# An attention and mixture-of-experts block: new instruction orders, split first loads, two banks for the last unit

## The edit

Four parts.

1. First loads. x of the first half was one transfer on SyncE's queue; now its two tiles go one on each queue, as the first load of each. `first` (conditioning column and the first modulation weights) and `proj` (projection weights and biases) are cut by partition, one half on each queue. The first half of `trig` moves from ScalarE's queue to SyncE's, behind `proj`.
2. The last unit's down product writes its two tiles to two banks and signals each one, instead of one bank and one signal.
3. `work_orders()` gets new durations for many steps, a new term `SETTLE` (time between a step and the next one that needs it on the same engine), and a last step `end` on VectorE.
4. The table `FAVOUR` is new. Parts 3 and 4 change the order of all engines, the banks and the number of `keep_warm` matmuls, but no operation of the computation.

```diff
         def _(sp):
-            sp.dma_start(xt[:, 0:HN, :], rows[:, 0:HN, :]).then_inc(x_loaded[0], 16)
-            sp.dma_start(proj_sb[:, :], proj_in).then_inc(proj_loaded, 16)
+            sp.dma_start(xt[:, 0:1, :], rows[:, 0:1, :]).then_inc(x_loaded[0], 16)
+            sp.dma_start(first_sb[0:P // 2, :], first_in[0:P // 2, :]).then_inc(first_loaded, 16)
+            sp.dma_start(proj_sb[0:P // 2, :], proj_in[0:P // 2, :]).then_inc(proj_loaded, 16)
+            sp.dma_start(trig_sb[:, :, half(0)], trig[:, :, half(0)]).then_inc(trig_loaded[0], 16)
...
         def _(act):
-            act.dma_start(first_sb[:, :], first_in).then_inc(first_loaded, 16)
-            act.dma_start(trig_sb[:, :, half(0)], trig[:, :, half(0)]).then_inc(trig_loaded[0], 16)
+            act.dma_start(xt[:, 1:HN, :], x.rearrange("(n p) e -> p n e", p=P)[:, 1:HN, :]).then_inc(x_loaded[0], 16)
+            act.dma_start(first_sb[P // 2:P, :], first_in[P // 2:P, :]).then_inc(first_loaded, 16)
+            act.dma_start(proj_sb[P // 2:P, :], proj_in[P // 2:P, :]).then_inc(proj_loaded, 16)
...
             n = HALVES * NF - 1
             dve.wait_ge(pool_sum, n)
-            dve.wait_ge(pe_down, n + 1)
             for t in range(HN):
-                cols = slice(t * P, (t + 1) * P)
-                v.scalar_tensor_tensor(out=xn[:, HN + t, :], in0=bank("down", n)[:, cols], scalar=comb[:, HN + t, NE - 1:NE],
+                dve.wait_ge(pe_last, t + 1)
+                v.scalar_tensor_tensor(out=xn[:, HN + t, :], in0=last_down(t), scalar=comb[:, HN + t, NE - 1:NE],
...
                 for t in range(HN):
-                    last = mm(bank("down", n)[:, P * t:P * (t + 1)], hid[:, n % BUFFERS, P * t:P * (t + 1)], wd_gb[:, n % NF, :], start=True, stop=True)
-                last.then_inc(pe_down, 1)
+                    dst = last_down(t) if n == HALVES * NF - 1 else bank("down", n)[:, P * t:P * (t + 1)]
+                    last = mm(dst, hid[:, n % BUFFERS, P * t:P * (t + 1)], wd_gb[:, n % NF, :], start=True, stop=True)
+                    if n == HALVES * NF - 1:
+                        last.then_inc(pe_last, 1)
+                if n < HALVES * NF - 1:
+                    last.then_inc(pe_down, 1)
...
+SETTLE = dict(pe=0, act=90, dve=150, pool=60, sp=0)
...
 FAVOUR = {
-    ("attend", 0): 2000, ("attend", 1): 3000, ("ckv", 0): -41750, ("ckv", 1): 11750, ("col", 0): -40250, ("col", 1): 250,
+    ("attend", 0): 25250, ("attend", 1): 7750, ("ckv", 0): 37500, ("col", 0): 15000, ("col", 1): 8000, ("epilogue", 0): 2500,
...
-        at = add("dve", 1000 if h == 0 else 900, ("stats", h), at=(3900, 10000)[h])
-        at = add("dve", 1400, ("rstd", h), at)
-        at = add("dve", 580, ("normed", h), at)
+        at = add("dve", (1060, 950)[h], ("stats", h), at=(3600, 10000)[h])
+        at = add("dve", (1250, 1400)[h], ("rstd", h), at)
+        at = add("dve", 520, ("normed", h), at)
...
-        at = add("dve", 1700, ("x1", h), pe, wo, empties=pe)
+        at = add("dve", 1850, ("x1", h), pe, wo, empties=pe)
         for i in range(2):
-            at = add("dve", (620, 470)[i], ("root", h, i), at)
+            at = add("dve", ((1000, 560), (1050, 760))[h][i], ("root", h, i), at)
...
-        at = add("dve", 710, ("scores", h), read[h])
-        at = add("dve", 470, ("highest", h), at)
-        routed[h] = add("dve", 750, ("combine", h), at)
+        at = add("dve", 950, ("scores", h), read[h])
+        at = add("dve", 690, ("highest", h), at)
+        routed[h] = add("dve", (850, 1200)[h], ("combine", h), at)
...
-            summed.append(add("pool", 690, ("sum", n), weighed[n], normed[h]))
+            summed.append(add("pool", 730, ("sum", n), weighed[n], normed[h]))
+
+    ends = add("dve", 700, ("end",), downs[-1], summed[-1])
...
-            at = max([free[eng] + switch, soonest[key]] + [end[a] + LATENCY[eng] * (a[0] != eng) for a in needs[key]])
+            at = max([free[eng] + switch, soonest[key]] + [end[a] + (SETTLE[eng] if a[0] == eng else LATENCY[eng]) for a in needs[key]])
```

More of the change, by code:

```diff
@@ L177, in adaln_block @@
         pe_gu, act_th, dve_p, dve_hid = sem("pe_gu"), sem("act_th"), sem("dve_p"), sem("dve_hid")
-        pe_down, act_ye, pool_sum, dve_out = sem("pe_down"), sem("act_ye"), sem("pool_sum"), sem("dve_out")
+        pe_down, pe_last, act_ye, pool_sum, dve_out = sem("pe_down"), sem("pe_last"), sem("act_ye"), sem("pool_sum"), sem("dve_out")
         block = ctx.enter_context(nc.Block())
@@ L202, in two_banks, with last_down @@
             return banks[:, a:b + 1:b - a, :]
+        def last_down(t):
+            return banks[:, bank_of["down", HALVES * NF - 1][t], 0:P]
         def half(h):
@@ L340, in gated_output @@
                 pool.wait_ge(pe_xT, HALVES)
-                pool.wait_ge(x_loaded[0], 16)
+                pool.wait_ge(x_loaded[0], 32)
                 pool.wait_ge(x_loaded[1], 16)
@@ L417, in _ @@
             act.activation(identr[:, :], ident[:, :], ACT.Copy).then_inc(act_const, 1)
-            act.wait_ge(first_loaded, 16)
+            act.wait_ge(first_loaded, 32)
             act.activation(cs_cols[:, :], first_sb[:, FIRST_C:FIRST_C + 1].broadcast_to([P, P]), ACT.Silu).then_inc(act_cs, 1)
@@ L761, in _ @@
                 if step[0] == "stats":
-                    dve.wait_ge(x_loaded[step[1]], 16)
+                    dve.wait_ge(x_loaded[step[1]], (32, 16)[step[1]])
                     norm_stats(xt, half_tiles(step[1]), *ln1[step[1]])
@@ L835, in _ @@
             wait(act_cs, 1)
-            wait(first_loaded, 16)
+            wait(first_loaded, 32)
             for m in range(2):
@@ L848, in project @@
             def project(h, k):
-                wait(proj_loaded, 16)
+                wait(proj_loaded, 32)
                 wait(hT_done[h], 1)
@@ L1063 @@
 FAVOUR = {
-    ("attend", 0): 2000, ("attend", 1): 3000, ("ckv", 0): -41750, ("ckv", 1): 11750, ("col", 0): -40250, ("col", 1): 250,
[L1065 to L1069, removed]
+    ("attend", 0): 25250, ("attend", 1): 7750, ("ckv", 0): 37500, ("col", 0): 15000, ("col", 1): 8000, ("epilogue", 0): 2500,
+    ("keys", 0): -10250, ("keys", 1): 61000, ("mask", 0): -6000, ("mask", 1): 250, ("queries", 0): -7500, ("route", 0): 18500,
+    ("row", 0): -4000, ("row", 1): 56000, ("setup", 0): 750, ("setup", 1): -18000, ("split", 0): -21750, ("split", 1): -36750,
+    ("turn", 0): 4000, ("turn", 1): 500, ("values", 0): 32750, ("values", 1): -4000, ("weigh", 0): -28000, ("weigh", 1): -10000,
+    "gated_weights": -4500, "gates": -1000, "high_weights": -12500, "kv": -3000, "low_weights": -24750, "mods": -4000,
+    "silu_table": -13500, "values": 1000, "wo": 500, "zeros": -10000,
 }
@@ L1106, in work_orders @@
     for h in range(HALVES):
-        at = add("dve", 1000 if h == 0 else 900, ("stats", h), at=(3900, 10000)[h])
-        at = add("dve", 1400, ("rstd", h), at)
-        at = add("dve", 580, ("normed", h), at)
+        at = add("dve", (1060, 950)[h], ("stats", h), at=(3600, 10000)[h])
+        at = add("dve", (1250, 1400)[h], ("rstd", h), at)
+        at = add("dve", 520, ("normed", h), at)
         xT = add("pe", 500, ("xT", h), at, takes=1)
-        hT = add("act", 560, ("hT", h), xT, empties=xT)
+        hT = add("act", 480, ("hT", h), xT, empties=xT)
         if h == 0:
             first_hT = hT
-        proj = [add("pe", 440, ("proj", h, k), hT, takes=1, at=7700) for k in range(4)]
-        rot = [add("dve", 400, ("rot", h, k), proj[k], empties=proj[k], at=(6500, 9500)[h]) for k in range(4)]
+        proj = [add("pe", 440, ("proj", h, k), hT, takes=1, at=6600) for k in range(4)]
+        rot = [add("dve", 400, ("rot", h, k), proj[k], empties=proj[k], at=(8300, 9500)[h]) for k in range(4)]
         low = []
         for t in range(2):
-            eng, ns = (("dve", 420), ("pool", 700))[h]
+            eng, ns = (("dve", 340), ("pool", 710))[h]
             at = add(eng, ns, ("add", h, t), rot[2 * t], rot[2 * t + 1])
@@ L1121, in work_orders @@
             gelus.append(at)
-            low.append(add("dve", 420, ("lo", h, t), at))
-        kv = add("pe", 520, ("kv", h), hT, takes=1, at=7700)
+            low.append(add("dve", 340, ("lo", h, t), at))
+        kv = add("pe", 550, ("kv", h), hT, takes=1, at=6600)
         ckv = add("act", 370, ("ckv", h), kv, empties=kv)
@@ L1129, in work_orders @@
             pe_k = add("pe", 245, ("keys", h, g), low[1], takes=1)
-            eng, ns = ("act", 280) if h else ("dve", 420 if g in DMA_QUADS else 1250)
+            eng, ns = ("act", 280) if h else ("dve", 400 if g in DMA_QUADS else 1190)
             keyed[h, g] = add(eng, ns, ("keys", h, g), pe_k, empties=pe_k)
-        pe_v = add("pe", 600, ("values", h), ckv, takes=1)
+        pe_v = add("pe", 640, ("values", h), ckv, takes=1)
         valued[h] = add("act", 580, ("values", h), pe_v, empties=pe_v)
@@ L1137, in work_orders @@
     table = add("act", 1300, ("exp_table",), *gelus)
-    gate = add("pe", 620, ("gates",), first_hT, takes=1, at=10600)
```

(28 more changed lines are left out.)

## What the kernel has to compute

```python
h = _layernorm(x, axis=-1) * (1 + ca) + sa
x = x + ga * attn(h)
h = _layernorm(x, axis=-1) * (1 + cb) + sb
x = x + gb * ffn(h)
```

```python
scores = jax.nn.sigmoid(gates)
_, inds = jax.lax.top_k(scores + expert_bias, 8)
selected = jnp.take_along_axis(scores, inds, axis=-1)
selected = selected / selected.sum(axis=-1, keepdims=True) * 2.826
h = jax.nn.silu(hg) * hu                       # per expert, 128 x 128 weights
y = jnp.einsum('bsed,bse->bsd', ye, combine)   # plus the shared expert
```

## Baseline

| | |
|---|---|
| time, median of 3 runs | 117.51 us (117.31 to 118.0) |
| the profiled execution's own time | 117.73 us |
| its span on the slowest core | 115.8 us (eight cores: 114.7 to 115.8) |
| mean granted TensorE clock | 0.994 to 1.000 |
| TensorE busy | 106.7 us (92%), 10.1 us of it in `keep_warm` |
| VectorE busy | 77.3 us (67%) |
| ScalarE busy | 81.3 us (70%) |
| GpSimd busy | 69.6 us (60%) |

### Its profile

One profiled execution on the slowest core, in us unless ns is written; L12 is line 12 of the kernel. 1 busy time (PEld: TensorE's weight loads), 2 busy tenths in 40 slices (PEclk: granted clock), 3 DMA queues, 4 the chain that ended last, 5 costly groups with the idle time before them and its releaser, 6 DMA issues. The chain is left out here.

```text
span 115.8 us, 2580 instructions; the slowest of 8 cores (114.7 to 115.8 us)
## 1 busy us (share of the span) xinstructions
PE 106.7 (92%) x879; PEld 85.1 (74%) x879; DVE 77.3 (67%) x197; ACT 81.3 (70%) x191; POOL 69.6 (60%) x121
## 2 busy tenths in 40 slices
PE   5959999999999999999979999999999969999960
PEld 2425667387786676587757969998989959999950
DVE  5475999987589999780762854869997963333322
ACT  3728877979934523587778947777779958888860
POOL 7719569499999999433314052556444566575770
PEclk9999999999999999999999999999999999999997
DMA  2999996133500000000000000000000000000001
GB/s 32 198 280 307 295 349 256 37 71 71 116 0 6 0 0 0 0 6 0 0 0 6 0 0 0 6 0 0 3 0 3 6 21 24 0 0 6 0 0 45
DMA packets 3608, 6.20 MB, mean 54 GB/s; under 512 B 363, under 2 KB 2956, under 8 KB 3212
## 3 DMA queue, kind: packets, MB, share of 16 engines
q1 hardware_dynamic: 3180, 5.65, 17.4%
q10 hardware_dynamic: 416, 0.39, 1.3%
HBM read 5.00 MB, written 0.26 MB: 45 GB/s over the span
## 5 line engine op out<-in xcount | busy, mean ns | idle before, releaser
L387 POOL TENSOR_TENSOR xt<-xt,probs 128x256 f32<-128x256 f32 x33 | 24.1, 730 | 20.4 <-ACT probs L537 16.2
L688 DVE TENSOR_REDUCE mx<-banks 128x2 f32<-128x768 f32 (+3 forms) x24 | 24.5, 1043 | 4.4 <-PE banks L907 4.1
L491 ACT ACTIVATE probs<-banks 128x768 f32<-128x768 f32 (+1 forms) x24 | 20.5, 891 | 8.8 <-PE banks L926 8.8
L1004 PE MATMUL banks<-wd_raw,probs 128*128 128x128 f32 x136 | 20.9, 277 | 1.7 <-DVE probs L758 1.7
L758 DVE TENSOR_TENSOR probs<-probs,banks 128x256 f32<-128x256 f32 x34 | 14.0, 419 | 12.6 <-PE banks L1004 11.4
L537 ACT ACTIVATE probs<-banks,comb 128x128 f32<-128x128 f32 x62 | 19.3, 367 | 2.2 <-PE banks L1004 0.7
L1004 PEld LDWEIGHTS banks<-wd_raw,probs 128*128 128x128 f32 x136 | 17.9, 190 | 2.1 <-ACT probs L537 1.3
L376 POOL TENSOR_SCALAR_AFFINE_SELECT probs<-probs 128x256 f32<-128x256 f32 x32 | 12.0, 407 | 11.1 <-ACT probs L491 10.8
L904 PE MATMUL banks<-k_stack,q_stack 128*128 128x512 f32 (+1 forms) x44 | 14.9, 420 | 0.0
L926 PE MATMUL banks<-qm_stack,k_stack 128*128 128x256 f32 (+1 forms) x96 | 14.8, 288 | 0.0
L926 PEld LDWEIGHTS banks<-qm_stack,k_stack 128*128 128x128 f32 x96 | 12.6, 190 | 1.1 <-ACT probs L491 0.4
(11 more groups left out here) (138 smaller groups left out, 216.6 us busy)
## 6 DMA issues: line engine op xcount, KB each, us to landing
wg_raw<-in_wg SPq DMA_DIRECT2D x1, 1088.0 KB, 10.4
wu_raw<-in_wu SPq DMA_DIRECT2D x1, 1088.0 KB, 13.5
wd_raw<-in_wd SPq DMA_DIRECT2D x1, 1088.0 KB, 15.6
k_stack<-rot SPq DMA_DIRECT2D x4, 128.0 KB, 2.7
proj_sb<-in_proj SPq DMA_DIRECT2D x1, 277.0 KB, 5.2
xt<-in_x SPq DMA_DIRECT2D x2, 128.0 KB, 5.2
trig_sb<-in_trig ACTq DMA_DIRECT2D x1, 256.0 KB, 6.1
trig_sb<-in_trig SPq DMA_DIRECT2D x1, 256.0 KB, 7.2
```

Source lines behind the costliest of these rows:

```text
L387: pool.tensor_tensor(y, y, ye[:, n % BUFFERS, :], ALU.add).then_inc(pool_sum, 1)
L491: act.activation(probs[h][:, g % 2, 2 * p:2 * p + 2, 512 * b:512 * b + width], two_banks("col", h, g, b, p)[:, :, 0:width], ACT.Exp, scale ...
L688: v.tensor_reduce(mx_of, src, AX.X, ALU.max).then_inc(dve_rows, 1)
L1004: last = mm(bank("down", n)[:, P * t:P * (t + 1)], hid[:, n % BUFFERS, P * t:P * (t + 1)], wd_gb[:, n % NF, :], start=True, stop=True)
```

## Timing with the edit

Run time went down by 3.1%.

The changed kernel takes 113.74 us (median of 4, 113.48 to 115.13) against 117.66 us for the kernel before on the same chip: ratio 0.969, 95% interval 0.961 to 0.978, faster by 3.9 us. (The ratio compares means, which gives 3.6 us; the medians differ by 3.9.) The profiled execution took 113.84 us.

What follows compares the result with a forecast made beforehand. The prediction took the kernel as bound by TensorE nearly everywhere, with gains only where it waits for a serial chain: 117.51 - 0.3 - 0.3 - 0.3 = 116.6 us, range 115.0 to 118.0.

Steps and rivals of the forecast that it cites:

- the start: First loads: x first on both queues cuts 0.3 to 0.6 us of VectorE's 1.54 us wait; 0.3 us credited.
- the tail: After the last TensorE step: the new order moves GpSimd's sums up, 0.3 us; two banks alone win nothing.
- the middle: TensorE's idle time at 50 to 60 and 90 to 94 us: ceiling 1.72 us, new order may give 0.3 us.
- The slower side: New orders put an attention or routing step late, TensorE idles 1.5 us more between stretches: 118.7 us; chance 0.16.

## Afterwards

### Why the prediction was wrong

The forecast was 116.6 us with a range down to 115.0, from three equal gains of 0.3 us at the start, in the tail and in the middle. The kernel took 113.74 us. The direction was right, the size was not, and the three terms were wrong in different ways: two of the three gains did not come at all, and the third was eight times as large.

- **Main cause of the measured outcome: the new orders.** With them and the old loads the kernel took 114.32 us (before: 117.70), 3.4 of the 3.9 us. They work by removing TensorE's waits for VectorE: TensorE's idle time from 50 to 94 us fell from 2.46 to 0.06 us, on all eight cores alike. Of these waits 1.60 us stood from 80 to 94 us, between the first half's feed-forward units and at the second half's first one, where the second half's epilogue and routing run on VectorE, and 0.77 us at 60 us, at the first half's second norm. The new orders also have fewer fillers, 27 `keep_warm` matmuls instead of 31, which is 1.2 us in the median over the cores (1.4 us on the slowest), and TensorE is recorded as 0.8 us less busy with the same computation (no less on the slowest core), for which no run gives a reason. Ahead of 50 us about 0.4 us of idle time came in.
- **The step that failed: "the middle".** The prediction took 1.72 us, the idle time of two windows, for the ceiling of what the middle could give, and credited 0.3 of it. The ceiling was wrong twice: the whole stretch from 50 to 94 us held 2.46 us, of which the unread window (60 to 90 us) had 0.75, and `keep_warm` matmuls, which look busy, were slack too. And the share was wrong: 2.40 of the 2.46 us were won, against the 0.3 us of the forecast. The evidence was in the diff: the old list had 710 + 470 + 750 = 1.93 us for VectorE's routing steps, and the trace of before shows that chain from 90.17 to 93.53 us, 3.4 us with no hidden product (the one that TensorE's down product needs) in between, right ahead of TensorE's longest wait in the middle (1.10 us). A list that is over a third too short at the very place where the engine waits is a cause, not a detail.
- **How the durations act.** With only the second half's residual, root and routing durations corrected in the kernel before, it took 116.09 us (1.6 us less); with only these set back in the changed kernel, it took 116.40 us (2.7 us more). Each time they moved the output transposes of the second half by 2.5 to 2.6 us. They are the one piece that was shown to gain by itself. A part of both effects may not be the place in the queue but VectorE's own time: its routing chain took 3.36 us before and 2.69 us with the corrected durations alone, 3.91 us in the changed kernel with these durations set back and 2.67 us in the changed kernel, although a hidden product lies inside the two shorter ones. The chain is longer where a GpSimd sum starts just ahead of some of its operations, which then last about as long as the sum. No run separates the two. The durations are not enough alone: with all durations new and the old priorities (the table of favours) the kernel took 117.79 us, no gain at all, though its chain was short too (2.69 us). Durations and priorities count as one change; the new priorities with all the old durations were not run.
- **The start was mis-sized through the choice of core.** The prediction read a wait of 1.54 us for x and statistics that begin at 4.87 us, from the slowest core. On the eight cores x was read at 3.76 to 4.87 us, median 4.07, while VectorE isn't free before 3.24 us. Its mechanism, that x shares the transfer with the other queue's first load, held: with x whole and the other queue empty, the median fell to 3.41 us. But the step "most of that moves everything behind" fell: with the new loads alone the kernel took 118.04 us (before: 117.70), no gain. ScalarE could read the conditioning load only 1.43 us later, which held back the modulation product ahead of the transposes, and the gate products then waited up to 1.3 us for `wmod`. The prediction had said that what comes later is needed only some us after; it had looked at biases and cosines, and not at these two. In the new order the loads may be worth up to 0.3 us by the median core's span (111.6 us with the old loads against 111.3), which the runs don't resolve.
- **The tail gave nothing.** The prediction said that two banks alone win nothing, and that the new order could win 0.3 us here; it didn't. The last steps keep their order, GpSimd's three sums take 2.46 us before and after, and VectorE waits 1.15 us for them both times. Neither the banks nor the `end` step shows in the trace. Two banks were not undone in a run of their own.
- **The slower side** was a poor schedule idling TensorE 1.5 us more in the seams. Its mechanism is real: the changed kernel with the old table of favours has 2.24 us of fillers between 24 and 50 us and loses the whole gain (117.79 us). The table that came with the change doesn't do it.

### What to carry to other kernels

Where the order comes from a scheduler with a list of durations, compare the list with the trace first, above all for the serial chain right ahead of the bound engine's longest waits; what is too short there is ranked too low and served too late. A new list needs a new search of the priorities, and a new look at the trace, since a duration can itself change with the order (here a chain of 2.67 to 3.91 us). Count idle time and fillers together over the whole stretch for the ceiling, on all cores, and size a gain at the start from all cores, with every load that the same change makes later.

### What the runs showed of the hardware

One VectorE operation of the routing took 0.77 us in some kernels and 0.19 us in others, at 128 x 32 elements. The timeline of before (slowest core), and under it that of after:

```profile
91.88 1.60 POOL L387 TENSOR_TENSOR xt<-xt,probs 128x256 f32<-128x256 f32 x2 [1.37 <-ACT probs L537]
91.90 0.77 DVE L736 SCALAR_TENSOR_TENSOR chosen<-eg,score 128x32 f32<-128x32 f32 x1
...
93.12 0.41 DVE L743 SCALAR_TENSOR_TENSOR comb<-chosen,rtotal 128x32 f32<-128x32 f32 x1
```

```profile
88.62 0.19 DVE L744 SCALAR_TENSOR_TENSOR chosen<-eg,score 128x32 f32<-128x32 f32 x1
88.68 1.61 POOL L394 TENSOR_TENSOR xt<-xt,probs 128x256 f32<-128x256 f32 x2 [1.68 <-ACT probs L545]
```

Where GpSimd's sum (0.73 us each) starts 0.00 to 0.03 us ahead of it, VectorE's operation lasts about as long as the sum; where it starts 0.06 to 0.17 us ahead of GpSimd's, it takes 0.19 us. The slow form stands on all eight cores of the kernel before and of the changed kernel with the old durations, the fast one on all eight cores of the kernel with the corrected durations alone, of the changed kernel, and of the changed kernel with the old loads or with the old favours. (With the new loads alone it is slow on seven cores and fast on the eighth, where both start at 95.38 us.) Other operations of the chain are stretched in the same way, as the first one in the changed kernel with the old durations, which takes 0.23 us in after:

```profile
88.12 0.73 POOL L394 TENSOR_TENSOR xt<-xt,probs 128x256 f32<-128x256 f32 x1 [0.35 <-ACT probs L545]
88.16 0.73 DVE L726 TENSOR_SCALAR eg<-eg 128x32 f32<-128x32 f32 x1 [0.72 <-ACT eg L519]
```

In each of these cases VectorE's operation ends 0.04 to 0.06 us after the sum. The whole routing chain took 3.36 us in the kernel before and 3.91 us here, against 2.67 us in after: up to 1.24 us ahead of TensorE's wait come and go with the order. What that makes of the total was not run by itself; the kernel with the old favours has the fast form and 2.69 us, and gains nothing.

The Trainium skill, SBUF — State Buffer, section "Who interferes with whom", says that a VectorE instruction with two SBUF inputs contends with a GpSimd instruction that reads SBUF, and that the order of issue decides which of the two blocks. The traces agree on VectorE's side, with 0.77 against 0.19 us; on GpSimd's side they show nothing, as its two sums took 1.60 us in the one case and 1.61 us in the other.

The same load of x, issued at about 0.8 us on every core, let the statistics start at times 1.1 us apart on the eight cores (3.76 to 4.87 us) in the kernel before. Where x goes first on both queues they lie within 0.03 us in after and within 0.11 us with the new loads alone, but they are 0.35 us apart (3.24 to 3.59) in the changed kernel with the old durations. On most of these cores they follow VectorE's memset, which ends at about 3.3 us, so the spread of the landing itself is hidden.

The load of `first` did not land sooner for being cut by partition over two queues: cut so and placed behind x, it was read at 5.36 us in the median instead of 3.93. The Trainium skill, SBUF — State Buffer, section "Can I just issue two DMAs to hit both halves?", says that two transfers on the two halves of the partitions serialize. The trace doesn't contradict it, but it can't show it alone, as the place behind x changed as well.
